# Macaron block with two expert layers: layer-norm statistics one sequence earlier, place matmuls and gates at the end of the step before

## The chip, the cores and the metric

The kernel runs on one core of a Trainium2 chip. It is one program that runs on five engines at once: TensorE (PE in the profile), VectorE (DVE), ScalarE (ACT), GpSimd (POOL) and SyncE (SP, which issues the transfers). Each engine executes its own list of instructions in order; semaphores hold an instruction back until another engine has got far enough, and whatever stands behind a waiting instruction on its engine waits too. The metric is the device time of one execution in microseconds.

## The reference

The input x has 16 sequences of 512 tokens with 128 features. Three sublayers follow each other, each with a residual:

```python
x = x + 0.5 * _L0_ffn_ref(_layernorm(x), Wr, We)      # first expert layer
x = x + _L0_attn_ref(_layernorm(x), Wq, bq, ...)      # causal attention, 16 heads, ALiBi
x = x + 0.5 * _L0_ffn_ref(_layernorm(x), Wr, We)      # second expert layer, same weights
```

An expert layer computes logits for 8 experts, takes the best two of each token, weighs them by a softmax over the two, and drops a token from an expert whose capacity of 193 places in the sequence is used up (a running count over the tokens decides):

```python
logits = jnp.einsum('btd,ed->bte', x, Wr)
top_vals, top_idx = jax.lax.top_k(logits, K)
w = jax.nn.softmax(top_vals, axis=-1)
pos_all = jnp.cumsum(oh, axis=1) - oh        # place of a token in its expert
keep = pos < C
out = jnp.einsum('btk,btkd->btd', w, gathered)
```

## The kernel before

x stays in SBUF for the whole program. A sequence is 4 tiles (t = 0 to 3) of 128 tokens. The expert layer computes all 8 experts densely for every token and multiplies each product by its gate, which is zero where the expert is not picked or is full. Attention lies between the two layers; its first pieces are interleaved with steps 5 to 15 of the first layer (the table `EARLY`), and the second layer's first pieces with the end of attention (the table `LATE`).

An expert layer is a pipeline over sequences. One step b does several stages for different sequences at once, and each engine has its own `step` function with its list for the step:

- TensorE: the transposes of sequence b+1 (`turn_h`, L279), the place matmuls of sequence b (`places`, L293 and L295: a running count of the picks), and then, tile by tile, the products with experts 0 to 3 (`experts_lo`, L303) and with experts 4 to 7 (`experts_hi`, L310). After tile 0 come the logits of b+1 (L286). The place matmuls wait for `picks` (route_step), the transposes for the normalised sequence and for the copy of the previous logits.
- ScalarE: the copy of the transposed sequence out of PSUM (L357), the products of experts 4 to 7 times their gates (L371; those of tile 3 of step b-1 come in step b, after the copy), the normalisation of sequence b+2 (L349), and an exponential for the router (L361).
- GpSimd: first the root of sequence b+2 (`take_root`, L416: 1/sqrt of variance plus eps), then for each tile t two half sums of the scaled products (L423, L430). Between the two, at L437, it adds the finished sum of the tile before into x. That addition waits for VectorE's last add into the same tile, since both write it.
- VectorE: 16 slots (t, k). In each is one add of an expert's product times its gate into x (L558): with even k, experts 0 and 1 of tile t; with odd k, experts 2 and 3 of tile t-1 (for t = 0 of tile 3 of the sequence before). So the last add into tile 2 stands in slot (3, 3). Between the adds are put: the layer norm statistics of b+2 (L473, at the step's start; aggregated at L480, eps added at L487), `nmr` = minus mean times root (`shift_mean`, L492, which waits for GpSimd's root), the routing of b+1 in eight pieces by the table `ROUTE_AFTER` (L506 to L542; `picks` is L529 in slot (2, 0)), and the gates of b (L550, piece 8), which wait for the place matmuls.

The tiles bn, mean_var, veps, rstd and nmr exist once; a stage for a sequence waits until the stage for the sequence before has read them. Loops over steps run as hardware loops in the middle of a layer and are written out at its ends.

## Time and profile before

| what | us |
|---|---|
| median of 3 runs | 827.36 (826.97 to 830.26) |
| profiled execution | 833.3, span 831.6 |
| TensorE busy | 784.7 (94%) |
| VectorE busy | 736.9 (89%) |
| ScalarE busy | 637.5 (77%) |
| GpSimd busy | 538.7 (65%) |

First layer, attention and second layer follow each other: some 165 us, 525 us and 140 us of the span. Busy shares are means over the three; in the expert layers TensorE and VectorE are both nearly always busy, and only the timeline of a single step shows who waits for whom. The time of an instruction in a timeline is its start after the beginning of the span; a matmul group's length includes the time until its results have landed, so the next group starts before it.

### The profile page before, as it was taken

Reading aid. Unit: us, or ns where it says so; the run is one execution under the profiler, and the core shown is the slowest. Engines: PE = TensorE matmul, PEld = TensorE weight load, DVE = VectorE, ACT = ScalarE, POOL = GpSimd, SP = SyncE. Lnnn points to the kernel's source line nnn. Section 1 sums busy time; section 2 is a strip of 40 time slices with the busy share of each in tenths; the row PEclk is TensorE's granted clock in tenths of the full one; section 3 lists DMA queues with packets and bytes.
Section 4 is the critical chain, followed back from the end, with each engine's and each line's share of the span. In section 5 each row is a group of like instructions: output and inputs, shape, how many; then the busy total and the mean of one; then the engine's idle time right before and its main releaser. Section 6 shows DMA issues by size and latency. Waiting matters only on the chain. (4 is left out here: it accounts for less than half of the span.)

```text
span 831.6 us, 23358 instructions
## 1 busy us (share of the span) xinstructions
PE 784.7 (94%) x6498; PEld 385.9 (46%) x6498; DVE 736.9 (89%) x2527; ACT 637.5 (77%) x1545; POOL 538.7 (65%) x838
## 2 busy tenths in 40 slices
PE   3998999989999999999999999999999999999996
PEld 2544544444444454454454444445444354445443
DVE  4799999988999999999999999999999838999996
ACT  2677777716988888888888888888878856776774
POOL 3687888855567567567467467467553436888787
PEclk9999999967999999999999999999999989999999
DMA  6700000332333233233233233233230000010011
GB/s 162 142 0 0 2 20 14 108 128 89 106 116 109 88 117 108 83 115 114 77 115 114 77 116 113 84 111 118 97 106 26 3 1 15 26 38 25 25 38 40
DMA packets 54974, 62.07 MB, mean 75 GB/s; under 512 B 5696, under 2 KB 48576, under 8 KB 54784
## 3 DMA queue, kind: packets, MB, share of 16 engines
q1 hardware_dynamic: 54912, 61.33, 23.1%
q8 instruction: 28, 0.46, 0.2%
q14 instruction: 34, 0.28, 0.1%
HBM read 31.70 MB, written 29.36 MB: 73 GB/s over the span
## 5 line engine op out<-in xcount | busy, mean ns | idle before, releaser
L1206 DVE TENSOR_REDUCE att_neg_max<-bank 128x1 bf16<-128x512 f32 (+3 forms) x704 | 409.4, 637 | 37.8 <-PE bank L967 34.4
L1078 ACT ACTIVATE att_probs<-bank 128x512 f32<-128x512 f32 x640 | 346.6, 596 | 55.2 <-PE bank L987 52.7
L1166 POOL TENSOR_SCALAR_AFFINE_SELECT att_probs<-att_probs 128x512 f32<-128x512 f32 x256 | 159.4, 635 | 203.6 <-ACT att_probs L1078 203.4
L987 PE MATMUL bank<-att_q_st,att_k_st 53*128 53x512 bf16 (+3 forms) x1024 | 211.7, 304 | 1.3 <-ACT att_probs L1078 1.1
L371 ACT ACTIVATE moe_scaled<-bank,moe_gates 128x128 f32<-128x128 f32 x512 | 145.3, 369 | 64.3 <-DVE moe_gates L550 32.0
L964 PE MATMUL bank<-att_k_st,att_q_st 51*128 51x384 bf16 (+2 forms) x768 | 180.9, 282 | 5.5 <-DVE att_neg_max L1206 4.2
L1004 PE MATMUL bank<-att_probs,att_v 128*32 128x512 f32 (+3 forms) x2048 | 178.7, 444 | 0.9 <-POOL att_probs L1166 0.4
L558 DVE SCALAR_TENSOR_TENSOR x<-bank,moe_gates,x 128x128 f32 (+1 forms) x512 | 159.7, 339 | 14.4 <-PE bank L303 10.8
L967 PE MATMUL bank<-att_k_st,att_q_st 64*128 64x128 bf16 x1024 | 160.1, 222 | 0.0
L964 PEld LDWEIGHTS bank<-att_k_st,att_q_st 51*128 51x128 bf16 x768 | 71.2, 95 | 176.7 <-DVE att_neg_max L1206 126.8
L303 PE MATMUL bank<-moe_we,moe_hT 128*128 128x512 f32 x256 | 137.8, 620 | 0.8 <-DVE x L1241 0.8
L310 PE MATMUL bank<-moe_we,moe_hT 128*128 128x512 f32 x256 | 132.3, 598 | 0.0
L423 POOL TENSOR_TENSOR moe_part<-moe_scaled 128x256 f32<-128x256 f32 x128 | 94.5, 738 | 27.1 <-ACT moe_scaled L371 21.6
L967 PEld LDWEIGHTS bank<-att_k_st,att_q_st 64*128 64x128 bf16 x1024 | 86.5, 96 | 0.5
L310 PEld LDWEIGHTS bank<-moe_we,moe_hT 128*128 128x128 f32 x256 | 49.1, 192 | 62.0 <-issue 57.0
L987 PEld LDWEIGHTS bank<-att_q_st,att_k_st 53*128 53x128 bf16 x1024 | 68.7, 94 | 10.9 <-ACT att_probs L1078 6.6
L1004 PEld LDWEIGHTS bank<-att_probs,att_v 128*32 128x32 f32 x2048 | 47.8, 109 | 47.3 <-issue 26.4
L437 POOL TENSOR_TENSOR x<-x,moe_part 128x128 f32 (+1 forms) x128 | 59.1, 462 | 14.1 <-DVE x L558 13.9
L349 ACT ACTIVATE moe_hn<-x,moe_nmr,moe_rstd 128x128 f32 (+1 forms) x120 | 49.4, 487 | 18.0 <-DVE moe_nmr L492 18.0
L430 POOL TENSOR_TENSOR moe_part<-moe_part 128x128 f32<-128x128 f32 x128 | 58.2, 455 | 0.2
L303 PEld LDWEIGHTS bank<-moe_we,moe_hT 128*128 128x128 f32 x256 | 43.9, 193 | 30.4 <-issue 23.5
L416 POOL TENSOR_TENSOR moe_rstd<-moe_veps,f_consts 128x4 f32<-128x4 f32 x32 | 32.5, 1017 | 36.0 <-DVE moe_veps L487 36.0
(83 smaller groups left out, 862.4 us busy)
## 6 DMA issues: line engine op xcount, KB each, us to landing
qk_parts<-att_parts SPq DMA_DIRECT2D x32, 384.0 KB, 2.5
att_q_st<-qk_parts SPq DMA_DIRECT2D x64, 192.0 KB
att_k_st<-qk_parts SPq DMA_DIRECT2D x64, 192.0 KB
qk_parts<-att_parts SPq DMA_DIRECT2D x32, 256.0 KB, 2.1
x<-in_L_attn_x SPq DMA_DIRECT2D x16, 256.0 KB, 3.1
qk_parts<-att_parts SPq DMA_DIRECT2D x32, 128.0 KB, 1.7
out<-x SPq DMA_DIRECT2D x16, 256.0 KB, 2.3
moe_we<-in_L_ffn_We SPq DMA_DIRECT2D x1, 512.0 KB, 5.1
```

What stands on the lines that cost most here:

```text
L303: nc.tensor.matmul(lo_ps[t][:], hT[par][:, t * P:(t + 1) * P], we[:, 0:HE, :], start=True, stop=True).then_inc(lo_out, 1)
L310: nc.tensor.matmul(hi_ps[t % 2][:], hT[par][:, t * P:(t + 1) * P], we[:, HE:E, :], start=True, stop=True).then_inc(hi_out, 1)
L371: ins = nc.scalar.activation(scaled[t % 2][:, e, :], hi_ps[t % 2][:, e, :], ACT.Copy, scale=gates[par][:, t, HE + e:HE + e + 1])
L423: nc.gpsimd.tensor_tensor(part2[t % 2][:], scaled[t % 2][:, 0:2, :], scaled[t % 2][:, 2:4, :], ALU.add).then_inc(part_step, 1)
L558: nc.vector.scalar_tensor_tensor(out=xt(b, t), in0=lo_ps[t][:, e, :], scalar=gates[par][:, t, e:e + 1], in1=xt(b, t), op0=ALU.mult, op1=AL ...
L964: nc.tensor.matmul(max_ps[m % RING][:, at:at + width - P], q_st[par][low:low + FAR_ROW, r, i * P:(i + 1) * P], k_st[par][low:low + FAR_ROW ...
L967: mm = nc.tensor.matmul(max_ps[m % RING][:, at + width - P:at + width], q_st[par][low:low + SIDE, r, i * P:(i + 1) * P], k_st[par][low:low ...
L987: mm = nc.tensor.matmul(exp_ps[m % RING][:, c:c + S - j * P], k_st[par][low:low + FINE_ROW, r, j * P:(j + 1) * P], q_st[par][low:low + FIN ...
L1004: mm = nc.tensor.matmul(pv_ps[VW * hh:VW * (hh + 1), j * P:S], v[par][:, j, 4 * half_at + hh, ab, :], probs[g % 2][:, n, c:c + S - j * P], ...
L1078: nc.scalar.activation(probs[g % 2][:, n, :], exp_ps[m % RING][:], ACT.Exp).then_inc(exp_done, 1)
L1166: nc.gpsimd.affine_select(out=view, in_=view, compare_op=ALU.is_ge, fill=0.0, base=0, pattern=[[0, 4], [1, P]], channel_multiplier=-1).the ...
L1206: nc.vector.tensor_reduce(neg_max[par][:, g // 2, g % 2, heads[0]:heads[0] + len(heads), i], max_ps[m % RING][:, 0:len(heads) * width].rea ...
```

## The change

- VectorE: the statistics, their aggregation and eps are done for sequence b+3 instead of b+2, in slots (2, 3), (3, 1) and (3, 2) instead of at the step's start and in (0, 0) and (0, 1). `shift_mean` of b+2 moves from slot (1, 0) to (0, 1). The gates of b+1 are computed in slot (3, 3) of step b, instead of those of b at the start of step b.
- TensorE: the place matmuls of b+1 stand at the end of step b, instead of those of b after the transposes of step b.
- GpSimd: its list is not changed. The root of b+2 is still the first instruction of step b, but its eps is there since step b-1.
- At the beginning the statistics of sequence 1, and between attention and the second layer those of sequence 2 and the place matmuls and gates of sequence 0, are brought forward accordingly.

```diff
@@ tensor_part
         def step(b, par, half, this, next1, next2, next3, between=None):
             if next1:
                 turn_h(b + 1, 1 - par)
             if this:
-                places(b)
                 experts_lo(b, par, 0)
...
                     experts_lo(b, par, t)
                     experts_hi(b, par, t)
+            if next1:
+                places(b + 1)
...
+            elif what == "places":
+                places(0)
@@ vector_part
         ROUTE_AFTER = {(1, 0): [0], (1, 1): [1], (1, 2): [2], (1, 3): [3], (2, 0): [4], (2, 2): [5],
-                       (2, 3): [6], (3, 0): [7]}
+                       (2, 3): [6], (3, 0): [7], (3, 3): [8]}
...
-            if next2:
-                statistics(b + 2, par, half)
             for t in range(T):
                 if between:
                     between(t)
                 if this:
-                    if t == 0:
-                        route(b, par, 8)
                     dve.wait_ge(lo_out, b * T + t + 1)
...
-                    if next2 and (t, k) == (0, 0):
-                        aggregate(b + 2)
                     if next2 and (t, k) == (0, 1):
-                        add_eps(b + 2)
-                    if next2 and (t, k) == (1, 0):
                         shift_mean(b + 2)
+                    if next3 and (t, k) == (2, 3):
+                        statistics(b + 3, 1 - par, half + par)
+                    if next3 and (t, k) == (3, 1):
+                        aggregate(b + 3)
+                    if next3 and (t, k) == (3, 2):
+                        add_eps(b + 3)
...
-            statistics(0, 0, 0)
-            aggregate(0)
-            add_eps(0)
-            shift_mean(0)
+            for b in range(2):
+                statistics(b, b, 0)
+                aggregate(b)
+                add_eps(b)
+                if b == 0:
+                    shift_mean(0)
...
-                for n in range(5, 8):
+                for n in range(5, 9):
                     route(0, 0, n)
@@ LATE
-        (2, 5): "normalise1", (2, 7): "exp_gap", (2, 9): "places", (3, 3): "gates"}
+        (2, 5): "normalise1", (2, 7): "exp_gap", (2, 9): "places", (3, 0): "statistics2", (3, 3): "gates"}
```

VectorE's list from the end of step 8 to slot (1, 1) of step 9 in the first layer, before (its first three rows are slots (3, 0) to (3, 3); line numbers of the changed kernel are three higher):

```order
L558 SCALAR_TENSOR_TENSOR x<-bank,moe_gates,x 128x128
L542 TENSOR_TENSOR moe_gw<-moe_g,moe_w 128x32
L558 SCALAR_TENSOR_TENSOR x<-bank,moe_gates,x 128x128 x3
L473 BN_STATS moe_bn<-x 128x6 x4
L550 SCALAR_TENSOR_TENSOR moe_gates<-bank,moe_gw 128x32
L558 SCALAR_TENSOR_TENSOR x<-bank,moe_gates,x 128x128
L480 BN_AGGR moe_mean_var<-moe_bn 128x2 x4
L558 SCALAR_TENSOR_TENSOR x<-bank,moe_gates,x 128x128
L487 TENSOR_SCALAR moe_veps<-moe_mean_var 128x4
L558 SCALAR_TENSOR_TENSOR x<-bank,moe_gates,x 128x128 x3
L506 COPY moe_L<-bank 128x32
L492 SCALAR_TENSOR_TENSOR moe_nmr<-moe_mean_var,moe_rstd 128x4
```

The same place in the changed kernel, from the statistics in slot (2, 3) on:

```order
L476 BN_STATS moe_bn<-x 128x6 x4
L561 SCALAR_TENSOR_TENSOR x<-bank,moe_gates,x 128x128
L545 TENSOR_TENSOR moe_gw<-moe_g,moe_w 128x32
L561 SCALAR_TENSOR_TENSOR x<-bank,moe_gates,x 128x128
L483 BN_AGGR moe_mean_var<-moe_bn 128x2 x4
L561 SCALAR_TENSOR_TENSOR x<-bank,moe_gates,x 128x128
L490 TENSOR_SCALAR moe_veps<-moe_mean_var 128x4
L561 SCALAR_TENSOR_TENSOR x<-bank,moe_gates,x 128x128
L553 SCALAR_TENSOR_TENSOR moe_gates<-bank,moe_gw 128x32
L561 SCALAR_TENSOR_TENSOR x<-bank,moe_gates,x 128x128 x2
L495 SCALAR_TENSOR_TENSOR moe_nmr<-moe_mean_var,moe_rstd 128x4
L561 SCALAR_TENSOR_TENSOR x<-bank,moe_gates,x 128x128 x3
```

Between the add in slot (3, 3) and `nmr` there were statistics, gates, five adds, aggregation, eps and the copy of the logits; now there are the gates and two adds.

TensorE's list at the start of step 14 of the second layer, before (moe_hn is the normalised sequence, moe_picks the picks):

```order
L310 MATMUL bank<-moe_we,moe_hT 128x512
L279 MATMUL bank<-f_consts,moe_hn 128x128 x4
L293 MATMUL bank<-moe_picks,bf_consts 128x32
L295 MATMUL bank<-moe_picks,bf_consts 128x24
L295 MATMUL bank<-moe_picks,bf_consts 128x16
L295 MATMUL bank<-moe_picks,bf_consts 128x8
L303 MATMUL bank<-moe_we,moe_hT 128x512
```

And in the changed kernel, where the first line still belongs to step 13:

```order
L310 MATMUL bank<-moe_we,moe_hT 128x512
L293 MATMUL bank<-moe_picks,bf_consts 128x32
L295 MATMUL bank<-moe_picks,bf_consts 128x24
L295 MATMUL bank<-moe_picks,bf_consts 128x16
L295 MATMUL bank<-moe_picks,bf_consts 128x8
L279 MATMUL bank<-f_consts,moe_hn 128x128 x4
L303 MATMUL bank<-moe_we,moe_hT 128x512
```

The place matmuls, which wait for `picks`, now stand in front of the transposes instead of behind them. GpSimd's rows and ScalarE's are in the same order in both kernels.

## Rows read from the trace of the kernel before

**Rows 1.** Busy time, columns in its first line: steps 1 to 14, both layers.
```profile
core 0: us, PE busy (x) PEld busy (x) DVE busy (x) ACT busy (x) POOL busy (x), PEclk, DMA share, GB/s
29.52:149.55 120.03, 113.92 (x433) 59.37 (x431) 114.56 (x658) 90.56 (x300) 99.78 (x175) 1.00 0.10 18
694.76:809.96 115.20, 112.22 (x419) 57.03 (x416) 107.78 (x627) 85.02 (x286) 91.95 (x166) 1.00 0.10 30
```

**Rows 2.** Timeline of TensorE, layer 2: start us, length us, engine, line, operation.
```profile
702.70 0.60 PE L279 MATMUL bank<-f_consts,moe_hn 128*128 128x128 f32 x4
...
711.09 0.60 PE L279 MATMUL bank<-f_consts,moe_hn 128*128 128x128 f32 x4
```

**Rows 3.** Timeline of TensorE, layer 2; in brackets idle time and releaser.
```profile
747.30 0.19 PE L293 MATMUL bank<-moe_picks,bf_consts 128*128 128x32 bf16 x1
...
755.92 0.65 PE L279 MATMUL bank<-f_consts,moe_hn 128*128 128x128 f32 x4 [0.49 <-DVE moe_first L523]
...
765.30 0.19 PE L293 MATMUL bank<-moe_picks,bf_consts 128*128 128x32 bf16 x1
```

**Rows 4.** Timeline of VectorE, layer 2, one step from picks to picks.
```profile
756.15 0.31 DVE L529 TENSOR_TENSOR moe_picks<-moe_first,moe_second 128x32 bf16<-128x32 f32 x1
...
758.14 0.85 DVE L558 SCALAR_TENSOR_TENSOR x<-bank,moe_gates,x 128x128 f32 x3
...
759.69 0.17 DVE L550 SCALAR_TENSOR_TENSOR moe_gates<-bank,moe_gw 128x32 f32<-128x32 f32 x1
...
760.01 0.35 DVE L558 SCALAR_TENSOR_TENSOR x<-bank,moe_gates,x 128x128 f32 x1
...
760.86 0.86 DVE L558 SCALAR_TENSOR_TENSOR x<-bank,moe_gates,x 128x128 f32 x3
...
761.64 0.19 DVE L506 COPY moe_L<-bank 128x32 f32<-128x32 f32 x1
...
762.09 0.69 DVE L492 SCALAR_TENSOR_TENSOR moe_nmr<-moe_mean_var,moe_rstd 128x4 f32<-128x4 f32 x1 [0.26 <-POOL moe_rstd L416]
...
762.70 0.34 DVE L558 SCALAR_TENSOR_TENSOR x<-bank,moe_gates,x 128x128 f32 x1
...
764.93 0.32 DVE L529 TENSOR_TENSOR moe_picks<-moe_first,moe_second 128x32 bf16<-128x32 f32 x1
```

**Rows 5.** Timeline of GpSimd in that step, and its releasing VectorE row.
```profile
755.43 0.34 DVE L558 SCALAR_TENSOR_TENSOR x<-bank,moe_gates,x 128x128 f32 x1
...
755.96 0.46 POOL L437 TENSOR_TENSOR x<-x,moe_part 128x128 f32 x1 [0.47 <-DVE x L558]
...
759.22 0.46 POOL L437 TENSOR_TENSOR x<-x,moe_part 128x128 f32 x1
...
759.63 0.45 POOL L430 TENSOR_TENSOR moe_part<-moe_part 128x128 f32<-128x128 f32 x1
...
761.04 1.02 POOL L416 TENSOR_TENSOR moe_rstd<-moe_veps,f_consts 128x4 f32<-128x4 f32 x1 [0.95 <-DVE moe_veps L487]
...
762.03 0.73 POOL L423 TENSOR_TENSOR moe_part<-moe_scaled 128x256 f32<-128x256 f32 x1
```

**Rows 6.** Timeline of GpSimd, layer 1, step 1.
```profile
33.03 1.02 POOL L416 TENSOR_TENSOR moe_rstd<-moe_veps,f_consts 128x4 f32<-128x4 f32 x1
```

**Rows 7.** Timeline of VectorE, layer 2, step 0.
```profile
686.87 0.15 DVE L492 SCALAR_TENSOR_TENSOR moe_nmr<-moe_mean_var,moe_rstd 128x4 f32<-128x4 f32 x1
```

**Rows 8.** Timeline of TensorE, layer 1, step 6.
```profile
74.65 0.66 PE L279 MATMUL bank<-f_consts,moe_hn 128*128 128x128 f32 x4 [2.17 <-DVE att_out_bias L1266]
```

**Rows 9.** Busy time of VectorE, attention's statistics and aggregation, in layer 1.
```profile
64.20:149.60 85.40, 2.46 (x16) 1.00 0.03 9
```

**Rows 10.** Timeline of VectorE, layer 1, splits for attention.
```profile
130.04 0.42 DVE L888 TENSOR_SCALAR att_parts<-att_qk 128x512 bf16<-128x512 f32 x1
...
138.10 0.68 DVE L891 TENSOR_TENSOR att_rest<-att_qk,att_parts 128x512 f32<-128x512 f32 x1
...
144.34 0.42 DVE L895 TENSOR_SCALAR att_parts<-att_rest 128x512 bf16<-128x512 f32 x1
```

More of the change, by code:

```diff
@@ L311, in experts_hi, with step @@
                              start=True, stop=True).then_inc(hi_out, 1)
-        def step(b, par, half, this, next1, next2, between=None):
+        def step(b, par, half, this, next1, next2, next3, between=None):
             if next1:
@@ L373, in scale_products, with step @@
             ins.then_inc(scaled_done, 1)
-        def step(b, par, half, this, next1, next2, between=None):
+        def step(b, par, half, this, next1, next2, next3, between=None):
             if next1:
@@ L437, in add_parts, with step @@
             nc.gpsimd.tensor_tensor(xt(b, t), xt(b, t), part1[t % 2][:], ALU.add).then_inc(part_step, 1)
-        def step(b, par, half, this, next1, next2, between=None):
+        def step(b, par, half, this, next1, next2, next3, between=None):
             if next2:
@@ L563, in vector_part, with step @@
         ROUTE_AFTER = {(1, 0): [0], (1, 1): [1], (1, 2): [2], (1, 3): [3], (2, 0): [4], (2, 2): [5],
-                       (2, 3): [6], (3, 0): [7]}
-        def step(b, par, half, this, next1, next2, between=None):
-            if next2:
-                statistics(b + 2, par, half)
+                       (2, 3): [6], (3, 0): [7], (3, 3): [8]}
+        def step(b, par, half, this, next1, next2, next3, between=None):
             for t in range(T):
@@ L618, in late @@
         def late(what):
-            if what in ("statistics0", "statistics1"):
+            if what[:-1] == "statistics":
                 b = int(what[-1])
-                statistics(b, b, 0)
+                statistics(b, b % 2, 0)
                 aggregate(b)
@@ L1361, in statistics @@
     def statistics(self, b):
-        if isinstance(b, int) and b <= 2:
+        if isinstance(b, int) and b <= 3:
             self.nc.vector.wait_ge(self.att["side_read"], self.att["use"](b + 1, "output"))
@@ L1380, in program @@
         def program(eng, one, mid, two, head_slot=None):
-            one.step(-1, 1, 0, False, True, True)
-            one.step(0, 0, 1, True, True, True)
+            one.step(-1, 1, 0, False, True, True, True)
+            one.step(0, 0, 1, True, True, True, True)
             with eng.Fori(0, EARLY_FROM // 2) as i:
-                one.step(2 * i + 1, 1, i + 1, True, True, True)
-                one.step(2 * i + 2, 0, i + 2, True, True, True)
+                one.step(2 * i + 1, 1, i + 1, True, True, True, True)
+                one.step(2 * i + 2, 0, i + 2, True, True, True, True)
             for b in range(EARLY_FROM, NSEQ):
-                one.step(b, b % 2, (b + 2) // 2, True, b + 1 < NSEQ, b + 2 < NSEQ, lambda at: mid.piece(b, at))
+                one.step(b, b % 2, (b + 2) // 2, True, b + 1 < NSEQ, b + 2 < NSEQ, b + 3 < NSEQ,
+                         lambda at: mid.piece(b, at))
             if one.end:
@@ L1403, in program @@
             mid.step(NSEQ - 1, 1, NSEQ // 2 - 1, extra=second_layer)
-            two.step(0, 0, 1, True, True, True, lambda at: mid.step(NSEQ, 0, NSEQ // 2, groups=(at,)))
+            two.step(0, 0, 1, True, True, True, True, lambda at: mid.step(NSEQ, 0, NSEQ // 2, groups=(at,)))
             if mid.end:
@@ L1407, in program @@
             with eng.Fori(0, NSEQ // 2 - 2) as i:
-                two.step(2 * i + 1, 1, i + 1, True, True, True)
-                two.step(2 * i + 2, 0, i + 2, True, True, True)
-            two.step(NSEQ - 3, 1, NSEQ // 2 - 1, True, True, True)
-            two.step(NSEQ - 2, 0, NSEQ // 2, True, True, False)
-            two.step(NSEQ - 1, 1, NSEQ // 2, True, False, False)
+                two.step(2 * i + 1, 1, i + 1, True, True, True, True)
+                two.step(2 * i + 2, 0, i + 2, True, True, True, True)
+            two.step(NSEQ - 3, 1, NSEQ // 2 - 1, True, True, True, False)
+            two.step(NSEQ - 2, 0, NSEQ // 2, True, True, False, False)
+            two.step(NSEQ - 1, 1, NSEQ // 2, True, False, False, False)
             if two.end:
```

## The prediction

> **What bounds the kernel now.** I read the busy time by stretch first, then the timelines of TensorE, VectorE and GpSimd for one step of the second expert layer. Steps are counted from 0; (t, k) is a slot of VectorE's step, with tile t and add k. The change leaves attention's own loop alone, so what counts is the two stretches from the place matmuls of step 1 to those of step 14, 13 steps each: 120.03 us in the first layer and 115.20 us in the second, 9.23 and 8.86 a step, at granted clock 1.00, the 2.4 GHz level [rows 1]. TensorE is busy 112.22 of the 115.20 us there, VectorE 107.78: both look like the bound.
>
> The timeline tells them apart. A step in which TensorE waits for nothing takes 711.09 - 702.70 = 8.39 us from transpose to transpose [rows 2]. A few steps later two steps take 765.30 - 747.30 = 18.00 us, 9.0 each, and TensorE stands still for 0.49 us before the transposes at 755.92, released by VectorE [rows 3]. So VectorE sets the pace once it has fallen behind. Its own step, from one `picks` to the next, is 764.93 - 756.15 = 8.78 us [rows 4], and in that lie 0.26 us of waiting for GpSimd's root, directly before `nmr` (L492), and 0.61 us for `nmr` itself (762.09 to the next add at 762.70). Another `nmr`, of the same shape, took 0.15 us [rows 7]; here it ends at 762.78 with GpSimd's addition (762.03 + 0.73 = 762.76) [rows 4, 5], so some 0.5 us of it is a stall behind GpSimd.
>
> **The change part by part.** Almost nothing is removed. VectorE executes the same instructions: statistics (b+3), their aggregation, eps and the gates now stand late in the step, `nmr` after the second add instead of after the fifth add and the copy of the logits. GpSimd's rows stand as before: the root of step b still comes after the last sums of step b-1. What is gone is only the wait of that root for eps, 0.95 us of GpSimd's idleness [rows 5].
>
> The question is when `nmr` can go. Let E be the end of the add at (3, 3), the last of the three that start at 758.14: 758.14 + 0.85 = 758.99 [rows 4]. GpSimd's program in front of the root is: addition into x of tile 2, which waits for exactly that add; the last half sum; the root.
> - From the end of an add to the addition that waits for it: 755.43 + 0.34 = 755.77 to 755.96, 0.19 us [rows 5].
> - Addition to half sum: 759.22 to 759.63, 0.41. The half sum to the root: 0.43, from its 0.45 us less the overlap seen between the rows [rows 5]. A root whose eps was ready, in step 1 of layer 1, started with no idle time [rows 6].
> - Root start to `nmr` start: 761.04 to 762.09, 1.05 us [rows 4, 5].
>
> Sum: `nmr` cannot start before E + 0.19 + 0.41 + 0.43 + 1.05 = E + 2.08. On VectorE there now stand between the two only the gates with the add's wait for them, 759.69 to 760.01 = 0.32, and two adds at 0.26 (three adds take 760.86 to 761.64 = 0.78): ready at E + 0.84 [rows 4]. VectorE stands still 2.08 - 0.84 = 1.24 us in every step. Before, statistics, aggregation, three more adds and the copy lay in this gap and hid the chain; they are now placed on the other side of it, where they cost their full time.
>
> Behind the waiting `nmr` in VectorE's queue stand the other adds and the whole routing of the next sequence, up to `picks`, on which TensorE's place matmuls wait, now at the end of its step and ahead of the transposes. So TensorE waits too, the transposes included. The new step is VectorE's own: 8.78 - 0.26 + 1.24 = 9.76, say 9.8 us, with `nmr` at its stalled 0.61. TensorE's 8.39 and the moved place matmuls are hidden beneath that. As bounds: without the stall of `nmr` (0.15 for 0.69) 9.76 - 0.5 = 9.3; with 0.3 us more of such stalls, since the other small operations with two SBUF inputs meet GpSimd at new moments, 10.05.
>
> The stall is the row's 0.69 against 0.15 us, ending with GpSimd's addition [rows 4, 5, 7]. The Trainium skill, in SBUF — State Buffer, section Who interferes with whom, has a rule for it: a VectorE instruction with two SBUF inputs and a GpSimd instruction that reads SBUF exclude each other, and whoever came first holds the port for its whole length. By that rule the moved `nmr` stalls again, since its new place, too, is directly behind the root, with GpSimd's next addition ready: the step is 9.8. If the stall belonged to the old place alone, it is 9.3 (the first rival below).
>
> The first step of a stretch starts without lag. There the root starts 33.03 - 29.52 = 3.51 us after the place matmuls [rows 1, 6], plus about 0.46 for the transposes that now stand between them and the experts (0.60 from first start to last end [rows 2], less the 0.14 or so in which the next matmul already runs); `nmr` 1.05 later; then 0.61 + 0.78 + 0.19 (copy) + 2.23 (762.70 to 764.93) to `picks` and 0.37 from there to the place matmuls (764.93 to 765.30) [rows 3, 4]: 9.2 us.
>
> Layer 2: 9.2 + 12 x 9.8 = 126.8 against 115.20: +11.6 us.
> Layer 1: the same 126.8, and on top the attention's early work on VectorE, which until now partly lay in steps where VectorE could catch up: statistics and aggregation 2.46 us and three splits of 0.42, 0.68 and 0.42, together 4.0 [rows 9, 10]. TensorE waits once for VectorE's output bias (2.17 us [rows 8]) and four times for VectorE's copy of the logits ahead of a transpose or projection for attention; with VectorE later in its step I add 2.5 us, between 0 and 6. That makes 133.3 against 120.03: +13.3 us.
> Steps -1, 0, 14 and 15: the first hold no sums of an earlier step in front of the root, the last have no `nmr`; the place matmuls ahead of the first transposes may cost a few tenths. I count 0, within 1.
> Sum: +24.9 us. The profiled execution takes 833.3 us (span 831.6), 5.9 over the median of the runs, so 858.2 in a profile of the same kind; on the median of 827.36 it is 852.
>
> **Rivals.**
> - *Slower, but less.* `nmr` is not stalled behind GpSimd, because the scaled products come later than the root's end, or GpSimd answers faster. Step 9.3, first step 8.7: layer 2 120.3 (+5.1), layer 1 120.3 + 4 + 1 (+5.3): about 838. Against it: the products of tile 0 need the gates, which are now ready a step earlier, so GpSimd's next addition is ready when the root ends, as in [rows 5].
> - *Faster: the root is out of the way.* If the root were done within 0.84 us of E, VectorE would run its 8.52 us without a wait, 8.0 without the stall, and TensorE's 8.39 would bound: 13 x 8.39 = 109.1 in layer 2 (-6.1) and about -4 in layer 1, 817. For it: GpSimd idles 0.95 us ahead of the root now, waiting for eps, and that wait does go. Against it: 2.08 us of GpSimd work and latency lie between E and `nmr`, and of them the change touches none. It decides from the point at which that chain falls under 0.84 us.
> - *The change doesn't do what it says.* "Root first in the following step" holds in the program text alone, as it did before; GpSimd's rows are the same. That is part of the forecast. If the idle time of 1.24 us just takes the place of what is saved (0.26 us, and TensorE's waits), the step stays near 9.0 and the time within a few us of 827. For that the chain would have to be 1.3, not 2.08.
> - *Slower by more.* In layer 1 the pieces for attention each delay transposes, products, sums and root in turn, and add 8 instead of 2.5 us, with stalls at 10.05 a step: 10.05 x 24 + 18.4 + 4 + 8 = 271.6 against 235.2, +36: 864. Losing the clock belongs here: TensorE would be idle some 1.4 us of 9.8. Against it: it idled 2.17 us at 74.65 [rows 8] and the granted clock of that stretch is 1.00 [rows 1].
>
> **How the numbers follow.** Forecast (step 9.8) 0.62; slower by less 0.20; slower by more 0.10; faster 0.06; no net difference 0.02. Predicted 852 us. The range goes from the milder case, 838, to just short of the worst, 862; what is left out is the faster case, no difference, and the outer halves of the two neighbours. A measurement of this kernel can tell about 0.5%, 4 us, from no change. Faster 0.06, same 0.03, slower 0.91.
>
> **What would show it.** In the changed kernel's timeline: (1) before nearly every `nmr` VectorE idle about 1.2 us, released by GpSimd's root; (2) GpSimd's root starting without idle time directly after the half sum, and the addition into x two rows before it waiting for VectorE; (3) `nmr` still 0.6 to 0.7 us long; (4) TensorE idle about 1.4 us before the place matmuls, released by `picks`, and none before the transposes behind them; (5) place matmuls 9.8 us apart. I am wrong if steps are 8.4 to 8.6 us apart, or if `nmr` finds its root done; the size is off if the wait is there but `nmr` is short.

## The result: slower, by nearly twice the forecast, and the profile after

The changed kernel takes 872.58 us (870.67 to 874.22, 4 runs) against 827.55 us for the kernel before on the same chip: 1.0528 times as long, 95% interval 1.0503 to 1.0553. Forecast were 852 us, with a range of 838 to 862. The direction and the mechanism came out as forecast, the size did not.

The busy time by stretch answers to [rows 1]; the stretches run over the same 13 steps of each layer.

```profile
core 0: us, PE busy (x) PEld busy (x) DVE busy (x) ACT busy (x) POOL busy (x), PEclk, DMA share, GB/s
27.23:173.01 145.78, 122.89 (x432) 60.38 (x431) 118.19 (x666) 93.31 (x299) 101.72 (x178) 0.95 0.10 20
717.23:847.36 130.13, 115.72 (x419) 56.25 (x417) 109.70 (x623) 89.17 (x286) 93.51 (x167) 1.00 0.09 27
```

Layer 2 lost 130.13 - 115.20 = 14.9 us where 11.6 were forecast, layer 1 145.78 - 120.03 = 25.75 us where 13.3 were. Layer 1 also shows something that was argued away: its mean granted clock is 0.95, not 1.00. Attention between the layers is unchanged (545.2 us before, 544.2 after, from step 14 of one layer to step 1 of the other).

VectorE in layer 2, from one `nmr` to the next, which answers to [rows 4]:

```profile
782.60 0.68 DVE L495 SCALAR_TENSOR_TENSOR moe_nmr<-moe_mean_var,moe_rstd 128x4 f32<-128x4 f32 x1 [1.12 <-POOL moe_rstd L419]
...
790.03 0.15 DVE L490 TENSOR_SCALAR moe_veps<-moe_mean_var 128x4 f32<-128x4 f32 x1
...
790.36 0.18 DVE L553 SCALAR_TENSOR_TENSOR moe_gates<-bank,moe_gw 128x32 f32<-128x32 f32 x1
790.70 0.61 DVE L561 SCALAR_TENSOR_TENSOR x<-bank,moe_gates,x 128x128 f32 x2 [0.16 <-DVE moe_gates L553]
792.51 0.68 DVE L495 SCALAR_TENSOR_TENSOR moe_nmr<-moe_mean_var,moe_rstd 128x4 f32<-128x4 f32 x1 [1.21 <-POOL moe_rstd L419]
```

The same moment on GpSimd, which answers to [rows 5]:

```profile
790.63 0.46 POOL L440 TENSOR_TENSOR x<-x,moe_part 128x128 f32 x1 [0.55 <-DVE x L561]
791.05 0.46 POOL L433 TENSOR_TENSOR moe_part<-moe_part 128x128 f32<-128x128 f32 x1
791.46 1.02 POOL L419 TENSOR_TENSOR moe_rstd<-moe_veps,f_consts 128x4 f32<-128x4 f32 x1
792.45 0.73 POOL L426 TENSOR_TENSOR moe_part<-moe_scaled 128x256 f32<-128x256 f32 x1
```

Read them together: the gates and two adds end at 791.31, then VectorE stands still for 1.2 us. GpSimd is not idle: its addition waited for VectorE's add, the half sum and the root follow without a gap, and `nmr` starts when the root ends. It is then 0.68 us long, behind the sum that starts at 792.45, and ends with it. Over layer 2's stretch, the list of VectorE's waits (what waited for what: us in total, times, longest) has as its first line

```profile
DVE moe_nmr L495 <- POOL moe_rstd L419: 16.7, 13, 2.6
```

that is, one wait in each of the 13 steps: 2.58 us in the first, 1.12 to 1.27 us in the other twelve. TensorE, which answers to [rows 3]:

```profile
786.58 0.19 PE L293 MATMUL bank<-moe_picks,bf_consts 128*128 128x32 bf16 x1 [0.75 <-DVE moe_picks L532]
786.62 0.22 PE L295 MATMUL bank<-moe_picks,bf_consts 128*128 128x24 bf16 x3
786.87 0.65 PE L279 MATMUL bank<-f_consts,moe_hn 128*128 128x128 f32 x4
...
796.56 0.19 PE L293 MATMUL bank<-moe_picks,bf_consts 128*128 128x32 bf16 x1 [0.80 <-DVE moe_picks L532]
796.60 0.22 PE L295 MATMUL bank<-moe_picks,bf_consts 128*128 128x24 bf16 x3
797.23 0.65 PE L279 MATMUL bank<-f_consts,moe_hn 128*128 128x128 f32 x4 [0.42 <-DVE moe_den L536]
```

It waits for `picks` before the place matmuls, and in every second step once more, 0.42 us, before the transposes. From the first expert matmul of a step to the next step's, layer 2 takes 9.32 and 10.60 us and then alternates between 9.83 and 10.36; the forecast was 9.8 for all but the first.

Layer 1 on TensorE, around the attention piece turn_h0 (L1020); it answers to [rows 8]:

```profile
114.93 1.02 PE L310 MATMUL bank<-moe_we,moe_hT 128*128 128x512 f32 x2
118.97 0.63 PE L1020 MATMUL bank<-f_consts,att_hn 128*128 128x128 f32 x4 [3.02 <-DVE moe_L L509]
119.44 1.45 PE L303 MATMUL bank<-moe_we,moe_hT 128*128 128x512 f32 x2
120.68 1.91 PE L310 MATMUL bank<-moe_we,moe_hT 128*128 128x512 f32 x2
122.39 1.49 PE L303 MATMUL bank<-moe_we,moe_hT 128*128 128x512 f32 x2
```

TensorE waits 3.02 us for the copy of the logits (moe_L, in slot (1,0), behind the waiting `nmr`), and then its matmuls, 1.02 us long before, take up to 1.91. The windows with the granted clock (PEclk, third number from the right) say why:

```profile
115.95:118.97 3.02, 0.00 (x1) 0.03 (x1) 1.79 (x7) 3.02 (x11) 2.34 (x4) 1.00 0.00 0
119.95:123.30 3.35, 3.35 (x6) 1.27 (x5) 3.16 (x20) 1.16 (x5) 1.14 (x3) 0.50 0.01 2
143.85:147.20 3.35, 3.35 (x5) 1.33 (x4) 1.98 (x16) 0.78 (x2) 1.32 (x3) 0.50 0.01 5
167.75:171.10 3.35, 3.35 (x5) 1.35 (x4) 3.06 (x18) 1.08 (x5) 2.03 (x4) 0.50 0.00 0
```

PEclk is the granted clock as a share of the higher level, 2.4 GHz. The first is the wait, with no matmul in it, the other three follow the waits of 3.02, 2.15 and 2.98 us for turn_h0, project_k and turn_h1. They run at the lower level, 1.2 GHz. A fourth such stretch, 78.9 to 82.3, follows a wait of 2.36 us for the attention's output bias. Layer 1 had none before.

### The profile page after: what moved, and what is told of

Same layout as the page of the kernel before. It is cut to its first block, busy times and chain, and to the rows that moved or that the text cites. A ratio compares the mean times of both kernels' runs of the same rounds, so it can differ in the third digit from the quotient of the medians.

```text
span 869.0 us, 23359 instructions
## 1 busy us (share of the span) xinstructions
PE 791.8 (91%) x6498; PEld 383.3 (44%) x6498; DVE 743.0 (86%) x2527; ACT 644.4 (74%) x1545; POOL 541.2 (62%) x838
## 4 chain that ended last, share of the span: by engine, by line
PE 56%; DVE 15%; issue 5%; POOL 2%; ACT 1%; DVEq 1%; DMA 1%; POOLq 0%; ACTq 0%
PE bank L1007 17%; PE bank L967 11%; PE bank L990 7%; DVE att_neg_max L1209 6%; PE bank L303 4%; PE bank L1022 4%; PE bank L310 3%; DVE x L561 3%; PE bank L1026 2%; PE bank L1046 2%; PE bank L970 2%; DVE x L1244 1%; PE bank L1037 1%; POOL moe_rstd L419 1%; DVE moe_top_at L520 1%
## 5 line engine op out<-in xcount | busy, mean ns | idle before, releaser
L303 PE MATMUL bank<-moe_we,moe_hT 128*128 128x512 f32 x256 | 139.7, 628 | 5.7 <-DVE x L561 4.0
L310 PE MATMUL bank<-moe_we,moe_hT 128*128 128x512 f32 x256 | 134.5, 608 | 0.0
L352 ACT ACTIVATE moe_hn<-x,moe_nmr,moe_rstd 128x128 f32 (+1 forms) x120 | 49.4, 486 | 11.1 <-DVE moe_nmr L495 10.1
L495 DVE SCALAR_TENSOR_TENSOR moe_nmr<-moe_mean_var,moe_rstd 128x4 f32<-128x4 f32 x32 | 18.7, 585 | 41.1 <-POOL moe_rstd L419 41.1
```

The costliest lines, as they stand in the source:

```text
L303: nc.tensor.matmul(lo_ps[t][:], hT[par][:, t * P:(t + 1) * P], we[:, 0:HE, :], start=True, stop=True).then_inc(lo_out, 1)
L310: nc.tensor.matmul(hi_ps[t % 2][:], hT[par][:, t * P:(t + 1) * P], we[:, HE:E, :], start=True, stop=True).then_inc(hi_out, 1)
```

## The experiments

Each was timed beside the kernel before; unless another base is named, it is the changed kernel with one edit. Layer times are those of the 13 steps, read from the first expert matmuls of the steps in one profiled execution. Attention between the layers takes 541 to 552 us in these executions, the longer ones with more time at half clock (23.9 us of the changed kernel's 544.2, 47.8 of experiment 10's 552), so a kernel time that moves by a few us says nothing of the layers; what an edit does to a layer is read from the layer's own time.

**1. The shift of the mean back in a later slot.**

```diff
-                    if next2 and (t, k) == (0, 1):
+                    if next2 and (t, k) == (1, 1):
                         shift_mean(b + 2)
```

> The changed kernel with one edit: nmr (shift_mean of b+2) moves from slot (0, 1) to slot (1, 1), behind the copy of the logits and the maxima. Theory A (VectorE waits in every step for the root, which stands on GpSimd behind the addition into x that waits for the add in slot (3, 3); and the copy of the logits, queued behind that wait, makes TensorE wait for attention's early pieces): VectorE reaches nmr about E + 2.3, after the root's E + 2.08, so the wait of 1.2 us goes, a step takes about 8.5 us, and the two stretches fall from 130.1 and 145.8 us to about 111 and 118: about 825 us. Theory B (the place matmuls at the end of TensorE's step, ahead of the transposes, are what costs): they are untouched, so little is gained, 860 us or more.

833.14 us, 1.0046 [1.0021, 1.0071] of before. Layer 1 120.91 us, layer 2 115.31; no half-clock stretch in layer 1, no wait before `nmr`. One slot number gives back 39 of the 45 us. The expected 825 was not reached: layer 2's steps alternate between 8.45 and 9.38 us instead of 8.5 throughout. Nearly all the loss hangs on the moment at which VectorE asks for the root; that statistics, gates and place matmuls stand elsewhere costs little. The edit puts `nmr` behind the copy of the logits as well, so it ends the wait and the copy's delay together; experiment 3 parts the two.

**2. The root earlier on GpSimd**: ahead of the addition into x of tile 2 in the step before, instead of first in the step.

```diff
+            if t == T - 1 and next3:
+                take_root(b + 3)
             if t > 0:
                 add_parts(b, t - 1)
...
-            if next2:
+            if next2 and isinstance(b, int) and b <= 0:
                 take_root(b + 2)
...
```

> The changed kernel with one edit on GpSimd: from the third sequence on, the root is taken one step earlier in the program, between the first half sum of tile 3 and the addition into x that waits for the add in slot (3, 3). nmr stays in slot (0, 1). Theory A: the root no longer stands behind 0.19 + 0.41 + 0.43 us of the chain, nmr can start at about E + 1.05, VectorE waits 0.2 us instead of 1.2, a step takes about 8.6 us: about 828 us. Theory B: 860 us or more. If the wait before nmr stays near 1.2 us, the root is late for another reason (eps or the products), and theory A's chain is wrong.

839.76 us, 1.0107 [1.0073, 1.0140]. Layer 2 is 114.22 us, layer 1 128.42, with 6.8 us at half clock behind the bias in the profiled execution. VectorE's waits for the root in layer 2 fall from 16.7 us to 2.3, and `nmr` itself from 0.68 to 0.41 us. The same wait, shortened from GpSimd's side with VectorE's order untouched, gives back 33 us. The two theories of where the wait comes from, GpSimd's order and VectorE's, are the two ends of one chain; either end shortens it. The expected 828 was missed, mostly by layer 1, 7.5 us longer than in experiment 1.

**3. The copy of the logits ahead of the waiting `nmr`.**

```diff
-        ROUTE_AFTER = {(1, 0): [0], (1, 1): [1], ...
+        ROUTE_AFTER = {(0, 1): [0], (1, 1): [1], ...
```

> The changed kernel with one edit: the copy of the logits (routing piece 0) moves from slot (1, 0) to slot (0, 1), directly ahead of nmr. The wait before nmr stays. Theory A's second half: in layer 1 TensorE's four pieces for attention wait for this copy, 3.0, 1.9, 2.2 and 3.0 us each; with the copy 2.5 us earlier the waits fall below 1 us, the stretch of layer 1 falls by about 8 to 10 us and that of layer 2 by nothing (within 0.5): about 863 us. If instead attention's own work on VectorE or ScalarE makes layer 1 slow, nothing changes: 872 us.

860.26 us, 1.0367 [1.0334, 1.0400], about the 863 expected: layer 1 136.52 us, 9.3 less, layer 2 129.48, 0.65 less. TensorE's waits for the four pieces are now 1.22, 0.43, 0 and 0.82 us instead of 3.02, 1.90, 2.15 and 2.98, and of the half-clock stretches only the bias's is left. VectorE's wait for the root is still there (14.8 us over the 13 steps of layer 1, 21.2 in the changed kernel): these 9.3 us are what it does to TensorE by way of that one copy.

**4. Place matmuls and gates as before, statistics and `nmr` as changed.**

```diff
+                places(b)
                 experts_lo(b, par, 0)
...
-            if next1:
-                places(b + 1)
...
```

> The changed kernel with the TensorE half of the change undone: the place matmuls of b stand behind the transposes of step b again, and the gates of b at the start of VectorE's step b. Statistics three sequences ahead and nmr in slot (0, 1) stay. Theory A: the chain between the add in slot (3, 3) and nmr is the same, the step stays at 9.8 us, only what the loop's branch adds on TensorE between place matmuls and transposes (0.4 us in every second step) may go: 865 to 873 us. Theory B: about 830 us.

871.52 us, 1.0497 [1.0451, 1.0542]. The move of places and gates is not the cause. Layer 2 takes 133.34 us, all steady steps 10.38 to 10.39, so with the move it is about 3 us shorter.

**5. TensorE kept busy during the waits, and nothing else.** Ahead of turn_h0, project_k and turn_h1:

```diff
+                        if any(what in ("turn_h0", "project_k", "turn_h1") for what in early_pieces(b, t)):
+                            repeat_lo(b, par, t)
                         between(t)
...
+        def repeat_lo(b, par, t):
+            pe.wait_ge(acc_step, added(b - 1, t, HE - 1))
+            for _ in range(2):
+                nc.tensor.matmul(lo_ps[t][:], hT[par][:, t * P:(t + 1) * P], we[:, 0:HE, :],
+                                 start=True, stop=True)
```

> The changed kernel, with one addition in layer 1: ahead of the three attention pieces turn_h0, project_k and turn_h1, for which TensorE waits 3.02, 2.15 and 2.98 us in the changed kernel, TensorE repeats the low expert matmul of its next tile twice into the bank that this matmul fills anyway (two times 1.02 us, of rows like those of L303). No wait is taken away, and the repeats are shorter than each wait, so the waits for the copy of the routing scores end when they did. Theory A (the loss in layer 1 beyond the forecast is partly the clock: each of these waits is followed by 3.4 us at half the granted clock): the half-clock stretches at 119.9, 143.8 and 167.7 go, the one at 78.9 behind the bias, which is left alone, stays; with matmuls at 1.02 instead of 1.91 us in them, some 1.0 to 1.7 us per stretch come back, layer 1's 13 steps take 141 to 143 us instead of 145.8, the kernel 867 to 870 against 872.6. Theory B (the clock falls whatever is run in the wait, or its loss lies beside VectorE, which is late anyway): layer 1 stays at 145 to 146.5, the kernel at 871 to 873.

871.16 us, 1.051 [1.048, 1.054]; layer 1 141.83 us. Windows of this kernel, columns as above, of layer 1, behind turn_h0, and behind project_q, which had no repeats:

```profile
26.78:168.61 141.83, 123.25 (x444) 60.69 (x443) 117.54 (x662) 93.16 (x299) 101.25 (x177) 0.99 0.09 17
117.98:121.32 3.34, 3.34 (x11) 1.80 (x12) 3.34 (x28) 2.42 (x8) 2.12 (x5) 1.00 0.01 2
129.35:132.70 3.35, 3.35 (x5) 1.35 (x4) 1.74 (x16) 1.07 (x3) 1.34 (x3) 0.50 0.00 0
```

The piece turn_h0 starts no earlier in its step (7.51 us after the first expert matmul in both), yet the steps with the three pieces are shorter: 13.69, 13.28 and 13.65 us become 11.98, 11.57 and 11.93, 1.71 us each. That is the price of one half-clock stretch, with the wait itself left in place. A new stretch came behind project_q's wait of 1.90 us, and its step went from 11.34 to 13.04. The net 3.95 us in layer 1 are as theory A expected. The kernel's time moved by less than the runs can tell (expected 867 to 870): in the profiled execution attention took 550.7 us instead of 544.2, with 37.5 us at half clock instead of 23.9, more than the gain of layer 1. Why it did, no run shows. The bias's wait is 2.37 us here and 2.36 in the changed kernel; this time the clock stayed up behind it, so the same wait does not always cost the clock.

**6. Layer 2's loop written out**, to see whether its branch makes every second step longer.

```diff
-            with eng.Fori(0, NSEQ // 2 - 2) as i:
+            for i in range(NSEQ // 2 - 2):
                 two.step(2 * i + 1, 1, i + 1, True, True, True, True)
```

> The changed kernel with the hardware loop over layer 2's steps 1 to 12 written out. Theory A (the step in layer 2 is what was forecast, 9.8 us, and the other 0.5 us of every second step is the loop's branch, which TensorE, idle at the step's end, no longer hides): all of layer 2's steps take 9.8 us, its 13 steps 127 to 128 us instead of 130.13, layer 1 as it was (145.8), the kernel 869 to 871 against 872.6. Rival B (the steps alternate because of the two buffers or the order of the two halves, not because of the branch): 9.83 and 10.36 us still alternate, layer 2 stays at 130 us, the kernel at 872 to 873.

873.39 us, 1.0537 [1.0507, 1.0566]: my theory A fell. Layer 2 takes 130.66 us, with steps of 9.80 and 10.37. TensorE's 0.42 us before the transposes is gone, and nothing was won: the mean steady step is 10.1 us with and without the branch. VectorE's multiplication into the weights, in a step of 9.80 and the next one of 10.37, and the GpSimd sums at those moments:

```profile
791.98 0.18 DVE L545 TENSOR_TENSOR moe_gw<-moe_g,moe_w 128x32 f32<-128x32 f32 x1
...
801.77 0.75 DVE L545 TENSOR_TENSOR moe_gw<-moe_g,moe_w 128x32 f32<-128x32 f32 x1
```

```profile
791.92 0.82 POOL L426 TENSOR_TENSOR moe_part<-moe_scaled 128x256 f32<-128x256 f32 x1
...
801.72 0.76 POOL L426 TENSOR_TENSOR moe_part<-moe_scaled 128x256 f32<-128x256 f32 x1
```

0.75 - 0.18 = 0.57 is as much as the steps differ by. The two instructions start within 0.06 us of each other in both steps; in the first GpSimd's row is the one that is longer than elsewhere (0.82 against 0.73 us), in the second VectorE's.

**7. Late `nmr`, both loops written out** (experiments 1 and 6, layer 1's loop too).

> The changed kernel with the shift of the mean in slot (1,1), as in the second experiment's neighbour that took 833.1 us, and with both layers' hardware loops written out. If the loop's branch is what makes every second step 9.38 instead of 8.45 us there, all 12 looped steps of layer 2 take 8.45 us: layer 2's 13 steps 110 us instead of 115.3, layer 1's 118.5 to 120 instead of 120.9, the kernel 825 to 828, below the kernel before (829.4 in the same runs). If the alternation has another cause, or fetching the longer program costs as much as the branch, it stays at 831 to 835.

828.31 us, 0.9993 [0.9976, 1.0010] of before. Layer 2 is 112.29 us, 3.0 less than in experiment 1, with steps of 8.64 to 8.66, not 8.45; the expected 110 was not reached. This is the best of the changed order, equal to the kernel before.

**8. The kernel before, both loops written out.**

> The kernel before with both layers' hardware loops written out: its steps alternate between 8.78 and 9.22 us in layer 2's loop, against 8.38 in steps written out. If the branch costs the difference, layer 2's 13 steps take 109 to 110 us instead of 115.2, layer 1's 118.5 to 119.5 instead of 120.0, the kernel 821 to 824; then the new order, even with the shift of the mean late, gives nothing over the old one once the branch is gone (825 to 828). If the alternation has another cause, it stays at 827 to 830.

829.16 us, 1.0015 [0.9993, 1.0036]: the expected gain did not come. Layer 2 takes 115.84 us, its first three steps 8.38 and the rest 9.06 to 9.08 instead of alternating 8.78 and 9.22. Layer 1 takes 124.43 us, 4.4 more than before, with 6.8 us at half clock behind the bias in this execution. Two of TensorE's rows, 9.07 us apart, and the ScalarE row in front of the second show what layer 2's step hangs on:

```profile
762.77 0.66 PE L279 MATMUL bank<-f_consts,moe_hn 128*128 128x128 f32 x4 [0.21 <-ACT moe_hn L349]
...
771.84 0.66 PE L279 MATMUL bank<-f_consts,moe_hn 128*128 128x128 f32 x4 [0.21 <-ACT moe_hn L349]
```

```profile
770.13 1.65 ACT L349 ACTIVATE moe_hn<-x,moe_nmr,moe_rstd 128x128 f32<-128x128 f32 x4 [0.61 <-DVE moe_nmr L492]
```

The transposes wait for ScalarE's normalised sequence, and that for VectorE's `nmr`; on this chain there is no branch of TensorE to save.

**9. `nmr` on ScalarE.** VectorE only negates the mean.

```diff
+        def shift_mean(b):
+            act.wait_ge(rstd_done, b + 1)
+            for t in range(T):
+                ins = nc.scalar.activation(nmr[:, t:t + 1], neg_mean[:, t:t + 1], ACT.Copy, scale=rstd[:, t:t + 1])
+            ins.then_inc(nmr_done, 1)
...
+            nc.vector.tensor_scalar(neg_mean[:], mean_var[:, :, 0], -1.0, 0.0, ALU.mult, ALU.add)
...
-                    if next2 and (t, k) == (0, 1):
-                        shift_mean(b + 2)
```

> The changed kernel with the shift of the mean taken off VectorE: VectorE negates the mean beside the addition of epsilon (one more tiny instruction, about 0.07 us), ScalarE multiplies it with the root, four small activations ahead of the normalisation that it issues anyway; nothing else moves, and GpSimd's root stays first in the step behind the addition into x. Theory A (all that the change loses in the plain steps is VectorE's wait of 1.1 to 1.2 us for the root, and the 0.68 us that the shift stands stalled behind GpSimd's next sum): some 1.8 us per step leave VectorE, TensorE sets the step again at 8.4 to 8.7 us, layer 2's 13 steps take 110 to 113 us instead of 130.1, layer 1's 118 to 123 instead of 145.8, none of the half-clock stretches of layer 1 is left but perhaps the one behind the bias; the kernel 821 to 828 against 872.6. Rival B (the order itself costs too: a late root delays the normalised sequence, or the picks come late whatever VectorE waits for): steps of 9.3 us and more, the kernel at 840 or above.

838.11 us, 1.0094 [1.0069, 1.0120]. VectorE no longer waits for the root, and 34 of the 45 us come back, but the steps are 8.88 and 9.06, between my two theories. TensorE's waits in layer 2 (as the list above) and ScalarE's timeline show the new bound:

```profile
PE bank L280 <- ACT moe_hn L359: 3.4, 9, 0.4
```

```profile
779.72 0.86 ACT L351 ACTIVATE moe_nmr<-moe_neg_mean,moe_rstd 128x1 f32<-128x1 f32 x4
780.71 1.65 ACT L359 ACTIVATE moe_hn<-x,moe_nmr,moe_rstd 128x128 f32 x4
```

The four activations take 0.86 us, the normalisation comes later by as much, and the transposes wait for it.

**10. The same with both loops written out.**

> As the kernel with the shift of the mean on ScalarE, with both hardware loops written out. With the shift late on VectorE that took layer 2 from 115.3 to 112.3 us and the kernel from 833.1 to 828.3; here VectorE has some 0.6 us of slack more per step, so that the steps are TensorE's 8.4 to 8.5 us: layer 2's 13 steps 109 to 111 us, the kernel 819 to 825, below the kernel before. If the collisions of VectorE with GpSimd only move to other instructions, the steps stay at 8.65 us and the kernel at 826 to 829.

833.59 us, 1.0049 [1.0029, 1.0069]; layer 2 112.56 us, steps of 8.63. The layers do as well as in experiment 7, the kernel does not, and the expected 819 to 825 was missed: its stretch from layer 1's to layer 2's steps is 552 us in the profiled execution instead of 545, of which 20.5 run at half clock ahead of layer 2. What causes that was not tested.

**11. The kernel before with `nmr` on ScalarE.**

> The kernel before with the same shift of the mean on ScalarE, its order otherwise kept (loops too). There VectorE waits 0.26 us for the root and stands 0.68 us in the shift in layer 2's steady steps, so up to 0.9 us per step leave VectorE, and the steps fall from a mean of 8.9 us towards TensorE's 8.4: layer 2's 13 steps 109 to 112 us instead of 115.2, the kernel 820 to 825. If the new order is worth something by itself once VectorE does not wait, the changed order with the shift on ScalarE is faster than this by 2 us or more; if not, they are equal or this is the faster.

832.80 us, 1.0052 [1.0035, 1.0069]: slower than before, against the expectation. Its steps are 9.08 and 9.18. In the order of before VectorE waits only 0.26 us for the root [rows 4]. Now it waits elsewhere: over layer 2's 13 steps 7.1 us for ScalarE's exponential, which stands behind the normalisation, and TensorE's transposes wait 6.3 us for the normalised sequence. That the longer chain over ScalarE costs more than it saves fits this, but no run takes it apart. The changed order with `nmr` on ScalarE (experiment 9, 838.11 us) is no faster than this one, and the two layers together take 239.8 us there and 239.4 here: the new order gains nothing even where VectorE doesn't wait for the root.

**12. The multiplication into the weights one slot later** (on experiment 6).

```diff
-                       (2, 3): [6], (3, 0): [7], (3, 3): [8]}
+                       (2, 3): [6], (3, 1): [7], (3, 3): [8]}
```

> The changed kernel with layer 2's loop written out (it alternates between 9.80 and 10.37 us, as the looped one does, and took 873.4 us), and with the multiplication into the expert weights (the routing's piece 7, 128x32 from two tiles of SBUF) one slot later, (3,1) instead of (3,0). Theory A (the 0.57 us between the two kinds of step is this one instruction, 0.75 us long where GpSimd's sum of two halves started just before it and 0.18 us where it did not): in slot (3,1), some 0.6 us later, it meets at most the sum's end, so all of layer 2's steps take 9.75 to 9.95 us, its 13 steps 126.5 to 129 us instead of 130.66, and the kernel loses 2 to 4 us against 873.4, to 869 to 872. Rival B (some longer cycle between the engines, in which the stall is only where the slack goes): steps of about 10.4 us remain, with another instruction stalled in them, layer 2 at 130 us or more.

871.70 us, 1.0500 [1.0453, 1.0547]. The alternation is gone: the steady steps take 10.06 to 10.08 us, and in each the row reads

```profile
792.22 0.46 DVE L545 TENSOR_TENSOR moe_gw<-moe_g,moe_w 128x32 f32<-128x32 f32 x1
```

0.46 is 0.28 over 0.18, and 9.80 + 0.28 = 10.08. So the alternation hangs on this stall, as theory A has it, but here the stall is halved and spread, not removed: the mean step, 10.07, is as good as experiment 6's, and layer 2's 130.18 us are outside the 126.5 to 129 expected. Whether the step would be shorter without the stall, or the stall only sits where the slack is (rival B), stays open.

## Why the prediction was right in its mechanism and wrong in its size

- *VectorE will stand still 1.24 us before `nmr`, released by the root.* Right: 1.12 to 1.27 us in the plain steps, with the chain add, addition, half sum, root as reckoned. Experiments 1, 2 and 9 remove the wait or most of it in three ways and give back 39, 33 and 34 us; the last two shorten `nmr`'s stall or take it off VectorE as well.
- *`nmr` keeps its stall of some 0.5 us.* Right: 0.68 us. The rival that hung on a short `nmr` fell with it.
- *The root has no idle time in front of it, TensorE waits for `picks`.* Right; TensorE waits 0.75 to 0.80 us where 1.4 was given. That nothing would wait behind that, at the transposes, was wrong in every second step (0.42 us).
- *The first step 9.2, the others 9.8, between 9.3 and 10.05.* First step right (9.32). The second is 10.60; the steady ones are 9.83 and 10.36, mean 10.09, just outside the bound. The upper bound held 0.3 us for further stalls of small VectorE instructions behind GpSimd, and there were more. One stands in every step: a multiplication of the routing, first row before, second row after.

```profile
756.98 0.18 DVE L534 TENSOR_TENSOR moe_g<-moe_second,moe_egap 128x32 f32<-128x32 f32 x1
...
787.03 0.74 DVE L537 TENSOR_TENSOR moe_g<-moe_second,moe_egap 128x32 f32<-128x32 f32 x1
```

  Two others got shorter (L542 0.15 instead of 0.37 us, L545 0.17 instead of 0.23), which leaves 0.28 a step. In every second step the addition of epsilon (L490) takes 0.46 instead of 0.15 us, another 0.15 a step on average; the shorter wait for the root takes off 0.07. That is about the 0.33 by which the mean is over 9.76, and the 9.83 of the plain steps is in part luck. That TensorE's 0.42 us at the loop's end shifts the products, and so GpSimd's sum, onto the addition of epsilon is a reading and not tested; experiment 6, without the branch, has another instruction stalled and the same mean. This made layer 2 14.9 instead of 11.6 us.
- *Layer 1: "with VectorE later in its step I add 2.5 us, between 0 and 6".* This is the step that failed. The waits for the four pieces grew from 0.93, 0.42, 0 and 1.33 us to 3.02, 1.90, 2.15 and 2.98, by 7.4 us (before, three of them waited, not four). The copy for which they wait stands shortly behind `nmr` in VectorE's program, so each takes the full wait, the stall, and VectorE's lag; I had counted it as one of many things that come later. (At the two projections the profile names no releaser; that they wait for the copy too is shown by experiment 3.) Experiment 3, which moves that copy alone, gives back 9.3 us. And a late piece makes the next one late, as the fourth rival had it. Here is the step after turn_h0, on GpSimd and VectorE:

```profile
127.06 0.73 POOL L426 TENSOR_TENSOR moe_part<-moe_scaled 128x256 f32<-128x256 f32 x1 [1.65 <-ACT moe_scaled L374]
...
128.57 1.02 POOL L419 TENSOR_TENSOR moe_rstd<-moe_veps,f_consts 128x4 f32<-128x4 f32 x1
...
129.62 0.68 DVE L495 SCALAR_TENSOR_TENSOR moe_nmr<-moe_mean_var,moe_rstd 128x4 f32<-128x4 f32 x1 [2.80 <-POOL moe_rstd L419]
```

  The products come late, GpSimd's sum waits for them, the root stands behind the sum, and VectorE waits 2.80 us instead of 1.2 before `nmr` and the next copy. Behind project_q and project_k it waits 2.47 and 2.66.
- *"Losing the clock": argued against by one wait of 2.17 us without a loss.* This was wrong, and the sum held nothing for it. Waits of 2.15 to 3.02 us were followed by 3.4 us at half clock, and a stretch costs 1.71 us (experiment 5). Four of them in the profiled execution are 3 x 1.71 and about 0.5 behind the bias (the two steps there take 12.96 + 9.81 us against 12.55 + 9.76 in experiment 5, because TensorE's next wait for `picks` is 0.34 us instead of 1.24): 5.6 us. One example without a loss does not bound the next wait, least of all a longer one.

Together: 133.3 - 2.5 + 7.4 + 5.6 = 143.8 of the 145.8 us. This is a tally and not a decomposition, for its terms overlap: experiment 3 takes away 7.6 us of the waits and three of the stretches, 12.7 us by these prices, and gives back 9.3, as TensorE waits for `picks` instead in two of those steps (0.59 and 0.66 us, none in the changed kernel). It also leaves out the longer plain steps, which layer 1 has as layer 2 has them. So how the 12.5 us that layer 1 lost beyond the forecast divide between waits and clock is known only roughly; that both are in it, experiments 3 and 5 show. The rival that had these two together, the slower by more, was the true one; it had a chance of 0.10 and a price, 864, that was too small as well. On top, the forecast took the profile of before at 5.9 us over its runs' median, while the profiled execution of after is the fastest of its four: the stretches lost 40.7 us, the medians differ by 45.0. The other three runs of after have a lower mean granted clock than the profiled one (0.966 to 0.973 against 0.978); where in them it is lost, no profile shows.

## What to carry to other kernels

A wait that is moved ahead in an engine's queue costs its length times the steps only for that engine; list what stands directly behind it, and who waits for each, because a wait on TensorE that grows from one to three microseconds may cost the clock as well. A chance for the clock belongs into the sum wherever a forecast makes TensorE's waits longer than any that the trace shows. Where two engines meet at small instructions, a step's time is uncertain by a whole such stall, so bound it by the longest row of the other engine, not by a few tenths.

## What was not expected of the hardware

- Repeating matmuls that nothing needs, inside a wait, kept the granted clock at 1.00 behind it and shortened each step concerned by 1.71 us; the kernel's time didn't follow (experiment 5).
- Two instructions of VectorE and GpSimd that start within 0.06 us of each other cost VectorE 0.57 us or nothing, and where it is nothing GpSimd's row is longer instead (experiment 6). The rule of the Trainium skill that the prediction used (SBUF — State Buffer, section Who interferes with whom), that whoever came first holds the port, fits the `nmr` behind GpSimd's sum. The rows of experiment 6 don't decide it: GpSimd's starts first in both steps, by 0.06 and 0.05 us, yet VectorE stalls only in the step of 10.37 us. For the addition of epsilon, with one tile as its input, 0.46 instead of 0.15 us was measured, with GpSimd's sum running beside it.
- Writing the loops out made the kernel before no faster (1.0015 [0.9993, 1.0036]), while it brought the order with the late `nmr` from 1.0046 [1.0021, 1.0071] to 0.9993 [0.9976, 1.0010].
